# A chunk's products with C shared nine to seven between VectorE and GpSimd, and dt, delta and residual items moved in TensorE's order

## The edit

VectorE makes the product with C of step 10 as well. TensorE issues dt3 in step 10 and not 11, res1 in step 12 and not 13, and the matmuls that finish delta 2 and 3 in steps 10 and 11, not 11 and 12. VectorE multiplies delta 2 with u at the end of step 12, not in the middle of step 13. On ScalarE `x2_1`, `u_out0` and `u_out1` stand a little later, `copy2` and `copy3` earlier.

```diff
-            ("dbc", 7, 2), ("dt0", 8, 0), ("h", 8, 1), ("dt1", 8, 2), ("dt2", 9, 1), ("dt3", 11, 0), ("res0", 12, 2),
-            ("res1", 13, 1), ("res2", 14, 0), ("res3", 14, 2)]
+            ("dbc", 7, 2), ("dt0", 8, 0), ("h", 8, 1), ("dt1", 8, 2), ("dt2", 9, 1), ("dt3", 10, 0), ("res0", 12, 2),
+            ("res1", 12, 1), ("res2", 14, 0), ("res3", 14, 2)]
-BY_VECTOR = [s for s in range(STEPS) if s % 2 == 1]
+BY_VECTOR = sorted([s for s in range(STEPS) if s % 2 == 1] + [10])
 BY_GPSIMD = [s for s in range(STEPS) if s not in BY_VECTOR]
-PE_SUM = {9: 0, 10: 1, 11: 2, 12: 3}
-
-VEC_MID = {"centre": 1, "centre2": 5, "du0": 11, "du1": 12, "du2": 13, "du3": 14}
-VEC_END = {"norm": 2, "norm2": 8}
-
-ACT_AT = {"square": (2, 1), "rstd": (2, 3), "x2_0": (3, 3), "x2_1": (4, 2), "u_out0": (4, 3), "u_out1": (5, 0), "u_out2": (5, 3), "u_out3": (6, 1),
+PE_SUM = {9: (0,), 10: (1, 2), 11: (3,)}
+
+VEC_MID = {"centre": 1, "centre2": 5, "du0": 11, "du1": 12, "du3": 14}
+VEC_END = {"norm": 2, "norm2": 8, "du2": 12}
+
+ACT_AT = {"square": (2, 1), "rstd": (2, 3), "x2_0": (3, 3), "x2_1": (4, 3), "u_out0": (5, 0), "u_out1": (5, 1), "u_out2": (5, 3), "u_out3": (6, 1),
           "square2": (6, 2), "u_silu01": (7, 3), "u_silu23": (8, 3), "rstd2": (9, 0), "dbc_out": (9, 3), "soft0": (10, 1),
-          "h_out": (10, 3), "soft1": (11, 0), "soft2": (12, 0), "copy0": (12, 1), "soft3": (12, 3), "copy1": (13, 0), "copy2": (13, 3),
-          "res_silu01": (14, 2), "copy3": (15, 0), "res_silu23": (2, 0)}
+          "h_out": (10, 3), "soft1": (11, 0), "soft2": (12, 0), "copy0": (12, 1), "soft3": (12, 3), "copy1": (13, 0), "copy2": (13, 2),
+          "res_silu01": (14, 2), "copy3": (14, 3), "res_silu23": (2, 0)}
...
                 def run(b):
                     for s in range(STEPS):
-                        if s in PE_SUM and b.pre:
-                            delta_sum(b, PE_SUM[s])
+                        if b.pre:
+                            for d in PE_SUM.get(s, ()):
+                                delta_sum(b, d)
                         for name in b.order:
                             if PE_STEP[name] == s:
                                 use(b, name)
```

## What the kernel has to compute

```python
u, res = split(layernorm_c(x) @ in_proj_w.T)                 # 512 + 512 channels
u = silu(causal_conv4(u) + conv_b)
dt, Bm, Cm = split(u @ x_proj_w.T)                           # 16, 16, 16
delta = softplus(dt @ dt_proj_w.T + dt_proj_b)
deltaA, deltaBu = exp(delta * A), delta * Bm * u             # by channel and state (16)
for t in range(4096):                                        # lax.scan
    state = deltaA[t] * state + deltaBu[t]
    y[t] = sum over states of state * C[t]
y = (y + u * D) * silu(res)
x = x + y @ out_proj_w.T
```

## The kernel as it stood

| | us |
|---|---|
| median of 3 runs | 6423.61 (6415.1 to 6424.43) |
| the profiled execution, time / span | 6420.18 / 6418.4 |
| PE busy | 5406.3 (84%) |
| DVE busy | 5004.5 (78%) |
| POOL busy | 4500.9 (70%) |
| ACT busy | 3183.9 (50%) |
| mean granted TensorE clock | 0.859 of full speed |

### Its profile

The page is one execution under the profiler, slowest core; times in us unless marked ns, Lnnn a source line. Parts: engine busy times, 40 slices in busy tenths (PEclk is TensorE's granted clock), DMA queues, the critical chain, the costliest instruction groups (busy, mean ns, idle before and its releaser), DMA issues. The chain is left out here.

```text
span 6418.4 us, 62072 instructions
## 1 busy us (share of the span) xinstructions
PE 5406.3 (84%) x16436; PEld 2207.4 (34%) x16436; DVE 5004.5 (78%) x5285; ACT 3183.9 (50%) x5160; POOL 4500.9 (70%) x1746
## 2 busy tenths in 40 slices
PE   6888898888888888879888749998789977869897
PEld 2222232222222222223222214443657634424343
DVE  4988888988888988888898869998776643320788
ACT  5767677676776766767767732222001122222222
POOL 5999999999999999999999950000678777746000
PEclk8787888877878888888888869999689998989998
DMA  4444444444444444534444443110210122222498
GB/s 94 106 100 116 96 109 108 101 108 101 109 107 105 107 106 96 119 92 110 107 104 105 101 144 134 48 55 33 57 46 22 35 50 44 54 54 53 150 358 289
DMA packets 298325, 647.10 MB, mean 101 GB/s; under 512 B 123010, under 2 KB 137858, under 8 KB 292258
## 3 DMA queue, kind: packets, MB, share of 16 engines
q1 hardware_dynamic: 244034, 535.14, 32.7%
q10 hardware_dynamic: 20448, 76.56, 3.1%
q0 software_dynamic: 33536, 32.32, 2.6%
HBM read 240.27 MB, written 135.07 MB: 58 GB/s over the span
## 5 line engine op out<-in xcount | busy, mean ns | idle before, releaser
L858 DVE TENSOR_TENSOR_SCAN hb<-da,carry,hb 128x512 f32<-128x512 f32 x2048 | 2486.4, 1265 | 345.0 <-ACT da L1115 329.3
L770 POOL TENSOR_TENSOR hb<-delta_du_by_state,b_by_state 128x2048 f32<-128x2048 f32 x512 | 2310.7, 4532 | 176.2 <-PE psy L983 99.1
L1115 ACT ACTIVATE da<-delta_du_by_state,a_by_state 128x512 f32<-128x512 f32 x2048 | 1369.6, 683 | 488.1 <-DVE hb L858 420.0
L775 POOL TENSOR_TENSOR hb<-hb,c_by_state 128x2048 f32<-128x2048 f32 x256 | 1156.8, 4519 | 145.3 <-ACT carry L1129 145.0
L983 PE MATMUL psy<-hb,fold 128*32 128x512 f32 x4096 | 687.3, 750 | 555.7 <-POOL hb L775 420.7
L1185 POOL DMA_INDIRECT src_rows<-node_src,s_idx x512 | 551.4, 1077 | 856.9 <-DMA s_idx<-edge_src_sorted 701.1
L1241 ACT ACTIVATE e_hid<-e_up,b 128x512 f32<-128x512 f32 x512 | 350.6, 687 | 1529.5 <-PE e_up L1223 1525.1
L1223 PE MATMUL e_up<-e_xn,w 128*128 128x512 f32 x2048 | 1005.6, 617 | 57.9 <-DMA e_xn<-x_normed 39.9
L1232 PE MATMUL e_down<-e_hid,w 128*128 128x512 f32 x2048 | 967.8, 597 | 39.5 <-ACT e_hid L1241 39.5
L961 PE MATMUL psg<-xn,w_in 128*128 128x512 f32 x1024 | 589.6, 723 | 26.5 <-ACT delta_du L1079 23.8
L1223 PEld LDWEIGHTS e_up<-e_xn,w 128*128 128x128 f32 x2048 | 400.1, 200 | 523.4 <-issue 520.5
(11 more groups left out here) (325 smaller groups left out, 5964.9 us busy)
## 6 DMA issues: line engine op xcount, KB each, us to landing
delta_du_by_state<-delta_du SPq DMA_DIRECT2D x2048, 128.0 KB, 2.4
early_expert_outputs<-e_y ACTq DMA_DIRECT2D x104, 512.0 KB, 2.6
y_in<-early_expert_outputs SPq DMA_DIRECT2D x26, 2048.0 KB, 18.4
b_by_state<-b_c_rows SPq DMA_DIRECT2D x128, 256.0 KB, 5.1
y_gates<-gates SPq DMA_DIRECT2D x32, 1024.0 KB, 13.5
x_in<-in_x SPq DMA_DIRECT2D x32, 512.0 KB, 3.7
c_by_state<-b_c_rows SPq DMA_DIRECT2D x128, 128.0 KB, 5.6
x<-in_x SPq DMA_DIRECT2D x32, 512.0 KB, 3.6
```

The costliest lines, as they stand in the source:

```text
L770: g.tensor_tensor(hb[s % 4][:, :, :], rep[d % 2][:, :, 1, :], bt[par][:, gr:gr + 1, :].to_broadcast([P, QB, T]), ALU.mult).then_inc(dbu_ma ...
L775: g.tensor_tensor(hb[s % 4][:, :, :], hb[s % 4][:, :, :], ct[par][:, gr // 2:gr // 2 + 1, :].to_broadcast([P, QB, T]), ALU.mult).then_inc( ...
L858: v.tensor_tensor_scan(hb[s % 4][:, q, :], da[DA_OF[e]][:, :], hb[s % 4][:, q, :], carry[:, QB * d + q, gr:gr + 1], ALU.mult, ALU.add).the ...
L1115: f(da[DA_OF[e]][:, :], rep[d % 2][:, q, 0, :], ACT.Exp, scale=a_rep[:, QB * d + q, gr:gr + 1]).then_inc(da_made, 1)
```

## Timing with the edit

About level: a run takes 0.42% less time than it did.

The changed kernel takes 6391.92 us (7 runs, 6385.18 to 6403.25) against 6423.07 us: ratio 0.9958, 95% interval 0.9947 to 0.9970. That is 31 us faster, where 108 us were forecast; the time lies inside the range of 6235 to 6400, near its slow end. The two profiled executions have spans of 6418.4 and 6390.1 us. From the first scan of chunk 0 to that of chunk 31 the loop lasts 3584.1 us before and 3550.8 us after, so a chunk takes 115.6 and 114.5 us: all of the gain is made in the loop.

What follows compares the result with a forecast made beforehand. GpSimd was fullest before, VectorE after the change; between their chunk sums of 109.7 and 115.1 us it took 113.3, saving 3.4 us over 32 chunks, 108 us: 6423.6 to about 6316 us, range 6235 to 6400.

Steps and rivals of the forecast that it cites:

- The bubble behind total 10: First-stage loop: TensorE waits 4.04 us before total 10; ScalarE idles 5.53, VectorE 3.89, GpSimd 2.46 us behind it.
- the 3.89 us: VectorE's wait for a decay behind total 10; up to this much per chunk was to go.
- GpSimd's 4.52 us per chunk: Product 10 leaves GpSimd, whose work per chunk falls from 108.6 to 104.1 us.
- one sum by VectorE, 115.1 us: Chunk after the change: VectorE's work of 106.1 us plus 9.0 us of remaining bubbles.
- one by GpSimd, 109.7 us: Chunk after the change: 116.7 us less 4.5 of GpSimd's work and 2.5 of its bubble.
- 113.3, a value between: Chunk time taken, as GpSimd arriving earlier also closes part of VectorE's waits: 3.4 us saved per chunk.
- The forecast of 108 us: Total saving in the first-stage loop: 3.4 us per chunk over 32 chunks, 6423.6 to about 6316 us.
- VectorE's extra 2.26 us: VectorE makes product 10 in 2.26 us, so its work per chunk rises to 106.1 us.
- a chunk of 116.7 us: Length of a first-stage chunk before: GpSimd's 108.6 us of work at 93.1% busy.

Runs made afterwards that it cites:

- the run with the short product: Changed kernel with VectorE's product 10 reading C from GpSimd's SBUF copy, that product cut to 64 of 512 columns: 6366.6 us, ratio 0.9914.
- With the whole product: Changed kernel with VectorE's product 10 reading C from GpSimd's SBUF copy, all columns multiplied: 6439.62 us, ratio 1.0030.

## Looking back

### Why the prediction had the sign right and the size wrong

**The main cause of the measured outcome.** The change is two changes with opposite signs. One is a set of moves: TensorE issues dt3, res1 and the matmuls that finish delta 2 and 3 ahead of totals that they stood behind, and a few items of ScalarE and VectorE shift with them. The moves alone take the kernel from 6422.8 to 6316.1 us, 107 us faster. The other hands the product with C of step 10 from GpSimd to VectorE. On top of the moves it costs 76 us and leaves 31. The handover costs time because VectorE is the engine that paces the chunk, because GpSimd isn't, and because it ties VectorE's next product to a late item of TensorE.

**The bubble behind total 10: right.** The prediction said that dt3 and a delta sum queued behind a total that waited for GpSimd, so that ScalarE (5.53 us), VectorE (3.89 us) and GpSimd (2.46 us) waited in turn. With the moves alone step 12 lasts 8.08 us instead of 10.91, and VectorE's wait for decays ahead of scans falls from 329.3 to 160.6 us over the run. But the 3.89 us were read from one chunk. VectorE waited 3.9 us at this place in 15 of the 28 chunks from 2 to 29; in the other 13 it waited 2.6 to 2.8 us here and 2.7 us again in step 14, where res1 stood behind total 12. The prediction hadn't named that second bubble; with the moves alone step 14 gives 1.3 us. The gain of the two steps, 4.1 us per chunk, is partly given back in other steps; a chunk is 3.3 us shorter.

**GpSimd's 4.52 us per chunk counted as a gain: wrong, and the step that failed.** GpSimd was the fullest engine (93.1% busy in the stretches read). For the chunk after the change the prediction had one sum by VectorE, 115.1 us, and one by GpSimd, 109.7 us, and took 113.3, a value between. A chunk took 114.5 us. GpSimd's relief bought nothing in any run. With GpSimd's product of step 12 cut to an eighth in the changed kernel, another 3.8 us per chunk off its work, the kernel got no faster (6404.4 against 6391.9 us). And two kernels whose GpSimd work differs by 136 us both take 6316 us. What it doesn't work it waits: its idle time before input products rose from 176.2 to 294.5 us. Its bubbles weren't slack beside a full engine; it waits for carries and totals that follow VectorE's scans, so it is full and still follows. The forecast of 108 us equals what the moves alone gave, and that is a coincidence: it had added a gain from the handover where there is a loss.

**VectorE's extra 2.26 us: rightly priced, wrongly set off.** The product took 2.26 us, as said. By the prediction's own terms for VectorE, 2.26 us more work and up to 3.89 us less waiting, the change would save 1.6 us per chunk, 52 us in all. Worked out from the two traces for chunks 2 to 29, VectorE is busy 103.3 us per chunk before and 105.3 after, and idle 12.8 and 9.7: 1.1 us saved. That VectorE's sum of 115.1 us lies within 0.6 us of the measured chunk is in part luck, as it starts from a chunk of 116.7 us, read from GpSimd's share, where the scans give 115.6.

**The wait for C, not foreseen.** VectorE reads C from one PSUM bank that TensorE refills for each of its products. With products on odd steps only, the refill for product 11 stands behind total 9, about a step early. With products 9, 10 and 11 in a row it can be made only after product 10 has read the bank, and it stands behind the sum of delta 2, dt3 and total 10, the very items that were moved ahead of that total. It costs a wait where TensorE runs them at half clock. A spread or a dt takes 2.07 us there and 1.12 us at the full clock, a total 1.94 and 1.07. In 19 of 28 chunks the granted clock of step 12 was 0.50 and VectorE waited 1.93 to 1.98 us for this refill; in the nine where it averaged about 0.9 it didn't wait. Over the run the waits for refills are 44.9 us. The two costs, this wait and the product's own time, hide each other: with product 10 cut to an eighth of its columns, the rest left unmultiplied, the kernel takes 6400.3 us, no less than 6391.9, because the wait grew to 110.9 us. With the refill for product 11 put behind total 9 and read by product 10 as well (which then takes the C of the wrong states), and the product whole, the kernel takes 6362.7 us; with the product cut as well it takes 6316.3 us, as with the moves alone. So taking the wait away is worth 29 us, and then the work 46 us; the work by itself, with the wait left, is worth nothing.

The Trainium skill, "PSUM — Partial Sum Buffer", section "Engine vs sequencer instructions", says that TensorE's matmuls start and complete in program order. The trace agrees: product 10 was ready at 1996.78 us, and its total started at 2000.10, right behind dt3.

What stays open: whether a place exists for the refill at which the ninth product would pay. A second bank for C was not tried; this part of the kernel holds eight PSUM banks already (three `psg`, three `da`, `psy` and `c_spread`). The 29 us hold the wait and one spread less per chunk together. The 46 us came with a higher clock: over the first 3700 us it was 0.81 with the product whole and 0.83 with it cut, and no run separates the two.

### What to carry to other kernels

The engine with the highest busy share need not pace the loop: before work is moved off it, ask what its idle time ends on, and if that follows another engine's output, the relief turns into waiting. When a change bundles moves, run the halves apart; here they are +107 and -76 us. The wait of one chunk is not the wait of all: here the chunks were of two kinds, by the granted clock and by which total came late, so read several before one is multiplied by 32. And when a single-buffered operand gets a consumer one step earlier, follow the producer's program order: the refill for the next one falls behind everything that stands ahead of the new consumer's own follow-up, and cutting the consumer then shows no gain.

### What the runs showed of the hardware

VectorE's product of 128x2048 took 2.26 us with C from PSUM and 5.54 us with C from SBUF beside a busy GpSimd. Cut to 128x256 it still took 3.68 us, where the one with C from PSUM took 0.395 us. GpSimd and VectorE in the run with the short product, from the timeline:

```profile
1872.40 9.01 POOL L771 TENSOR_TENSOR hb<-delta_du_by_state,b_by_state 128x2048 f32<-128x2048 f32 x2
...
1878.01 3.68 DVE L845 TENSOR_TENSOR hb<-hb,c_by_state 128x256 f32<-128x256 f32 x1
```

GpSimd's second product of that row ends at 1881.41 us, and VectorE's, begun at 1878.01, ends 0.28 us later. With the whole product:

```profile
1901.51 8.99 POOL L771 TENSOR_TENSOR hb<-delta_du_by_state,b_by_state 128x2048 f32<-128x2048 f32 x2
...
1907.11 5.53 DVE L844 TENSOR_TENSOR hb<-hb,c_by_state 128x2048 f32<-128x2048 f32 x1
```

GpSimd's instruction ended at 1910.50 us and VectorE's 2.15 us later. So it is for all 32 whole products of the run, 2.15 us each time, whatever the product took in all (5.52 to 6.40 us). This reads as VectorE standing until GpSimd's instruction is over and then running for about as long as with C from PSUM. The Trainium skill, "SBUF — State Buffer", section "SBUF: two separate sides", says that VectorE and GpSimd share a pair of ports as an exclusive lock for a whole instruction, and that a VectorE instruction with two SBUF inputs takes part in it. The trace agrees.
